# Node projection, degree counts and edge scores in one block, with flags stored by tile and the first 48 row gathers behind the scatters

## The edit

`embed_nodes` and `prepare_edges` become one function, `front`, whose main part is one block. x is loaded in ten pieces, and statistics are taken piece by piece. Each of 25 steps g projects two node tiles, transposes and scores edge chunk g and counts degrees of chunks 2g and 2g+1, while VectorE normalises for step g+2. Chunks 25 to 48 are transposed and scored after the counts; the scatters are released by the first edges' numbers. Edge attributes have four buffers, one-hots four slots (in the memory of `F`). `et` stays in memory, and its first-edge scatters read it there; it is stored once. The goes-on flags are turned into rows by tile (`CONTP`) and `attend` reads them from there. The gather slots lie in the memory that held x, and the gathers of the first three chunks are issued in `front`, behind the scatters. `ACC` is cleared by GpSimd in the gathering block and no longer by VectorE in the setup block.

```diff
+        with ExitStack() as early:
+            GX = sb(early, "GX", [128, max(NT * D, SL * UT * (D + H0))])
+            a_in = sem.gather("arows", SL)
+            with phase():
+                constants(nc, sem, ident, iota, below, ones, epsc)
+                front(nc, sb, ps, sem, sems, x, src, dst, edge_attr, W_fc, attn_h, attn_t, W_e, attn_e, GX, a_in, ident,
...
+            def _(sp):
...
+                load_x(1)
+                for c in range(ER):
+                    load(c)
+                    load_x(2 + c)
+                sp.wait_ge(v_zero, 1)
+                sp.dma_start(STARTD.rearrange("(p j) h -> p (j h)", j=ES), V[:, :]).then_inc(zero_in, 16)
+                for q in range(2 + ER, NX):
+                    load_x(q)
+                for g in range(NGR):
+                    if g > 0:
+                        load(g - 1 + ER)
+                    store(g)
+
+                sp.dma_start(ETD.rearrange("(p i) h -> p (i h)", i=NT), ETS[:, :]).then_inc(etd_out, 16)
...
+                sp.dma_start(CONTQ[:, :, :], CONTD.rearrange("(b q p) -> q b p", q=QB, p=EP)).then_inc(cq_in, 16)
+                load(n + 2)
+                sp.wait_ge(cq_in, 16)
+                cp = CONTP.rearrange("m (c j) -> m c j", j=EP)
+                for u in range(QB // UT):
+                    sp.dma_start(cp[:, u:NCH:QB // UT, :], CONTQ[u * UT:(u + 1) * UT, :, :]).then_inc(cont_out, 16)
...
+                for c in range(n + 3, NCH - 3):
+                    load(c)
+
+                sp.wait_ge(st, 16 * NT)
+                sp.dma_start(F[:, :], STARTD.rearrange("(p j) h -> p (j h)", j=ES)).then_inc(f_in, 16)
+                for c in range(NCH - 3, NCH):
+                    load(c)
...
+            def _(pool):
+                nc.gpsimd.memset(V[:, :], 0.0).then_inc(v_zero, 1)
+
+                pool.wait_ge(etd_out, 16)
+                pool.indirect_dma_start(C0[:, :], None, ETD[:, :],
+                                        bass.IndirectOffsetOnAxis(ap=DXI[:, 1:2], axis=0)).then_inc(c0_in, 16)
+
+                pool.wait_ge(zero_in, 16)
+                pool.wait_ge(first_ready, 1)
+                for i in range(NT):
+                    pool.indirect_dma_start(STARTD[:, :], bass.IndirectOffsetOnAxis(ap=FIRSTI[:, i:i + 1], axis=0),
+                                            ETS[:, i * H0:(i + 1) * H0], None,
+                                            bounds_check=EA - 1, oob_is_err=False).then_inc(st, 16)
+
+                for k in range(2):
+                    pool.wait_ge(stored[k], 32 * ((NGR + 1 - k) // 2))
+                pool.wait_ge(src_ready, 2)
+                for t in range(SL * UT):
+                    pool.indirect_dma_start(arow(GX, t // UT, t % UT), None, FT[:, :],
+                                            bass.IndirectOffsetOnAxis(ap=SRCT[:, t:t + 1], axis=0)
+                                            ).then_inc(a_in[t // UT], 16)
...
+                for g in range(NGR):
+                    turn_edges(g)
+                    count(2 * g)
+                    if g + 1 < NGR:
+                        turn(g + 1)
+                    if 2 * g + 1 < NCH:
+                        count(2 * g + 1)
+                    score(g)
+                    project(g)
...
+                late = NGR + 10
+                for c in range(NGR + 2, NCH):
+                    turn_edges(c)
...
+                    score(c)
...
+                for g in range(NGR):
+                    copy_edges(g)
+                    if g + 1 < NGR:
+                        copy_turned(g + 1)
+                    keep(g)
+                    rows(g)
...
+                for g in range(NGR):
+                    if g + 2 < NGR:
+                        if chunk_of(g + 2) > chunk_of(g + 1):
+                            spread(chunk_of(g + 2))
+                        norm(g + 2)
+                    for c in range(2 * g + 2, min(2 * g + 4, NCH)):
+                        onehots(c)
+                    if g + 3 < NGR and chunk_of(g + 3) > chunk_of(g + 2):
+                        stats(chunk_of(g + 3))
...
+                dve.wait_ge(v_ready, NCH)
+                for h in range(2):
+                    a = slice(h * HF * H0, (h + 1) * HF * H0)
+                    nc.vector.tensor_tensor(V[:, a], V[:, a], F[:, a], ALU.add).then_inc(parts_ready, 1)
...
-                cv = CONTD.rearrange("(c m j) -> m c j", m=UT, j=EP)
                 for h in range(H0):
-                    sp.dma_start(CONTU[h * UT:(h + 1) * UT, 0:NCH * EP].rearrange("m (c j) -> m c j", j=EP), cv).then_inc(ld, 16)
+                    sp.dma_start(CONTU[h * UT:(h + 1) * UT, 0:NCH * EP], CONTP[:, :]).then_inc(ld, 16)
...
-                nc.vector.memset(ACC[:, :], 0.0)
...
+                nc.gpsimd.memset(ACC[:, :], 0.0).then_inc(acc_zero, 1)
+                for t in range(SL * UT, ES):
                     c, m = divmod(t, UT)
-                    if m % WB == 0 and c >= SL:
+                    if m % WB == 0:
 
                         pool.wait_ge(g_free, c * WG + m // WB + 1)
```

More of the change, by code:

```diff
@@ L53, with arow @@
 PARTS = (slice(0, 112), slice(112, P))
+SL = 3
+def arow(GX, k, m):
+    return GX[:, (k * UT + m) * (D + H0):(k * UT + m + 1) * (D + H0)]
 def hold(eng, sem, value, pace):
@@ L253, in row_stats, with front @@
     nc.vector.bn_stats(ST[:, ds(i * 6, 6)], X[:, ds(i * D, D)])
-def embed_nodes(nc, sb, ps, sem, sems, pace, x, W_fc, attn_h, attn_t, X, ST, MEAN, RSTD, ident, epsc, FT, ETD):
-    x_in, w_in = sem("x_in"), sem("w_in")
+def front(nc, sb, ps, sem, sems, x, src, dst, edge_attr, W_fc, attn_h, attn_t, W_e, attn_e, GX, a_in, ident, iota, below,
+          epsc, FT, ETD, STARTD, PRED, CONTD, CONTP, RANKD, MEAN, RSTD, ST, DEG, RDEG, FIRSTI, RANKI, SRCT, RELT, GOES, BASEI):
+    C = 16
+    NCH = ES // C
+    WX = D + 2 * H0
+    NGR = NT // GT
+    XC = 5
+    NX = NT // XC
+    ER = 4
+    NQ = ES // QB
+    HF = ES // 2
     with ExitStack() as s:
-        W = sb(s, "Wext", [128, KD, D + 2 * H0])
+        X = GX[0:P, 0:NT * D]
+        W = sb(s, "Wext", [128, KD, WX])
         AH = sb(s, "AH", [128, D])
@@ L264, in embed_nodes @@
         TMP = sb(s, "Wtmp", [128, D])
+        WE = sb(s, "WE", [128, D])
+        AE = sb(s, "AE", [128, D])
+        VB = sb(s, "VB", [128, 2 * H0])
+        ZB = sb(s, "ZB", [128, 128], bf16)
+        MV = sb(s, "MVa", [P, NT, 2])
+        SD = sb(s, "SDa", [P, NT])
+        xn = [sb(s, f"xn{k}", [P, GT, D]) for k in range(2)]
+        xnT = [sb(s, f"xnT{k}", [128, GT * KD * P]) for k in range(2)]
+        row = [sb(s, f"row{k}", [P, GT, D + H0]) for k in range(2)]
+        ETS = sb(s, "ETS", [P, NT * H0])
@@ new lines, in front @@
+        V = sb(s, "V", [EP, ES * H0])
+        F = sb(s, "F", [EP, ES * H0])
+        DX = sb(s, "DX", [EP, ES + 2])
+        DXI = sb(s, "DXI", [EP, ES + 2], i32)
+        ebuf = [sb(s, f"ebuf{k}", [EP, C * DE]) for k in range(ER)]
+        eT = [sb(s, f"eT{k}", [128, C // 2 * EP]) for k in range(2)]
+        HS = 4
+        FB = F[:, :].bitcast(bf16)
+        hotA = [FB[:, k * C * P:(k + 1) * C * P].rearrange("p (c a) -> p c a", a=P) for k in range(HS)]
+        hotB = [FB[:, HS * C * P + k * C * NT:HS * C * P + (k + 1) * C * NT].rearrange("p (c b) -> p c b", b=NT)
+                for k in range(HS)]
@@ new lines, in front @@
+        QI = sb(s, "QI", [QB, NQ, EP], i32)
+        QF = sb(s, "QF", [QB, NQ, EP])
+        DA = sb(s, "DA", [EP, ES])
+        DB = sb(s, "DB", [EP, ES])
+        CONTQ = sb(s, "CONTQ", [QB, NQ, EP])
+        DT = sb(s, "DT", [NT, P])
+        INC = sb(s, "INC", [P, 2, NT])
+        NEQ = sb(s, "NEQ", [P, NT])
+        UN = sb(s, "UN", [P, NT])
+        TOT = sb(s, "TOT", [P, 2])
+        CONT = sb(s, "CONT", [EP, ES])
+        RK = sb(s, "RK", [EP, ES])
+        ONE = sb(s, "ONE", [EP, ES])
@@ new lines, in front @@
+        C0 = sb(s, "C0", [EP, H0])
+        OFF = sb(s, "OFF", [EP, 1])
+        TOTR = sb(s, "TOTR", [EP, 1])
+        RQ = QF
+        OFFQ = sb(s, "OFFQ", [QB, NQ])
+        NEXQ = sb(s, "NEXQ", [QB, NQ])
+        GQ = sb(s, "GQ", [QB, NQ, EP])
+        BASEF = sb(s, "BASEF", [1, ES])
+        pT = ps(s, "pT", [128, 512])
+        pF = [ps(s, f"pF{m}", [128, 512]) for m in range(GT)]
+        pE = [ps(s, f"pE{k}", [128, 512]) for k in range(2)]
+        pS = ps(s, "pS", [128, 512])
+        pH = ps(s, "pH", [128, 512])
@@ new lines, in _ @@
+                for c in range(NCH - 3, NCH):
+                    load(c)
+                pv = PRED.rearrange("(p j) h -> p (j h)", j=ES)
+                for h in range(2):
+                    a = slice(h * HF * H0, (h + 1) * HF * H0)
+                    sp.wait_ge(parts_ready, h + 1)
+                    sp.dma_start(pv[:, a], V[:, a]).then_inc(parts_out, 16)
+                sp.wait_ge(cont_out, 16 + 16 * (QB // UT))
+                sp.wait_ge(parts_out, 32)
+            @block.gpsimd
+            def _(pool):
[9 more added lines that the diff above has]
```

(212 more changed lines are left out.)

468 lines of the change are left out of this document (148 added, 320 removed).

## The program it belongs to

```python
feat = _layernorm(x)                                   # (6250, 256)
ft = (feat @ W_fc).reshape(N, H, D)                    # 8 heads of 32
eh = einsum('nhd,hd->nh', ft, attn_h)
et = einsum('nhd,hd->nh', ft, attn_t)
fe = (edge_attr @ W_e).reshape(-1, H, D)               # (100000, 64) @ (64, 256)
ee = einsum('ehd,hd->eh', fe, attn_e)
e = leaky_relu(eh[src] + ee + et[dst], negative_slope=0.2)
a = softmax of e over the edges of one dst
x = x + segment_sum(ft[src] * a[:, :, None], dst) + bias
```

## The kernel as it stood

| | before |
|---|---|
| median of 3 runs | 4054.32 us |
| profiled execution, its own time / span | 4057.75 / 4056.0 us |
| busy, of the span: TensorE, VectorE, ScalarE, GpSimd | 69%, 50%, 31%, 46% |
| mean granted TensorE clock, 1 being 2.4 GHz | 0.652 |
| chunk loop of `prepare_edges`, last product | 530.8 us |
| scatters of `et`, first to last | 540.6 to about 617 us |
| store of `PRED` issued | 649.9 us |
| setup block of `attend` | 661.3 to about 700 us |
| row gathers of `attend`, first and last | 701.0 and 1688.1 us |

### Profiler output for the unedited kernel

The page is one execution under the profiler, slowest core; times in us unless marked ns, Lnnn a source line. Parts: engine busy times, 40 slices in busy tenths (PEclk is TensorE's granted clock), DMA queues, the critical chain, the costliest instruction groups (busy, mean ns, idle before and its releaser), DMA issues. The chain is left out here.

```text
span 4056.0 us, 55218 instructions
## 1 busy us (share of the span) xinstructions
PE 2799.7 (69%) x12617; PEld 2342.5 (58%) x12617; DVE 2045.3 (50%) x6423; ACT 1248.6 (31%) x4529; POOL 1860.0 (46%) x1922
## 2 busy tenths in 40 slices
PE   3599920476777677620899958888888888167098
PEld 2499920466677666510677736666666667146087
DVE  3344413788888888834444453333333333552243
ACT  1111100344444544420233323333333333142022
POOL 0000051777777777526000017777777773700533
PEclk9755555677766877755888865656666667555555
DMA  3322215444444444252400023333333333500232
GB/s 93 105 74 76 72 26 106 111 112 111 112 112 112 111 111 113 74 142 61 109 0 0 0 84 106 105 106 106 105 106 105 106 106 114 101 8 0 72 111 62
DMA packets 290843, 349.33 MB, mean 86 GB/s; under 512 B 168657, under 2 KB 221929, under 8 KB 290103
## 3 DMA queue, kind: packets, MB, share of 16 engines
q0 software_dynamic: 100000, 235.17, 21.2%
q1 hardware_dynamic: 190616, 111.70, 11.7%
HBM read 289.53 MB, written 61.04 MB: 86 GB/s over the span
## 5 line engine op out<-in xcount | busy, mean ns | idle before, releaser
L1248 POOL DMA_INDIRECT Gb<-normed_rows,SRCT x784 | 742.4, 947 | 731.3 <-SPq L1240 492.7
L1268 PE MATMUL pAb<-HOTb,Gb 128*128 128x128 f32 x3136 | 833.9, 421 | 194.3 <-DMA Gb<-normed_rows,SRCT 114.9
L873 POOL DMA_INDIRECT G<-ft_rows,SRCT x784 | 749.4, 956 | 275.3 <-issue 231.9
L1268 PEld LDWEIGHTS pAb<-HOTb,Gb 128*128 128x128 f32 x3136 | 650.1, 292 | 378.2 <-DMA Gb<-normed_rows,SRCT 291.1
L1010 PE MATMUL apA<-AHOT,G 128*128 128x129 f32 x3136 | 589.7, 364 | 156.0 <-DVE G L1150 129.3
L1010 PEld LDWEIGHTS apA<-AHOT,G 128*128 128x128 f32 x3136 | 550.6, 272 | 197.2 <-DVE G L1150 154.2
L1310 DVE TENSOR_TENSOR ACC<-ACC,pAb 128x256 f32 x784 | 330.6, 422 | 642.6 <-PE pAb L1268 568.6
L939 ACT ACTIVATE ACC<-apA 128x254 f32 x784 | 301.1, 384 | 487.4 <-PE apA L1010 435.2
L1287 ACT ACTIVATE HOTb<-OFFb 128x1024 f32<-128x1024 f32 x98 | 103.6, 1057 | 607.3 <-PE pAb L1268 607.2
L640 POOL DMA_DIRECT2D ETS<-et_rows x1 | 0.8, 758 | 533.8 <-ACTq L637 533.8
L1283 ACT ACTIVATE OFFb<-iota,NRELb 128x128 f32<-128x128 f32 x784 | 239.6, 388 | 6.7
(11 more groups left out here) (366 smaller groups left out, 4555.1 us busy)
## 6 DMA issues: line engine op xcount, KB each, us to landing
ebuf<-in_edge_attr_dram SPq DMA_DIRECT2D x49, 448.0 KB
G<-ft_rows,SRCT POOLq DMA_INDIRECT x784
Gb<-normed_rows,SRCT POOLq DMA_INDIRECT x784, 2.7
X<-in_x_dram SPq DMA_DIRECT2D x2, 5600.0 KB
rows_by_expert<-PADT SPq DMA_DIRECT2D x1, 10360.0 KB, 40.8
sT<-rows_by_expert SPq DMA_DIRECT2D x80, 129.5 KB, 2.1
ft_rows<-row SPq DMA_DIRECT2D x25, 257.8 KB
sums_by_rank<-rrowa SPq DMA_DIRECT2D x49, 128.0 KB, 1.7
```

The source lines that it names most:

```text
L873: pool.indirect_dma_start(G[c % SL][:, m, :], None, FT[:, :], bass.IndirectOffsetOnAxis(ap=SRCT[:, t:t + 1], axis=0)).then_inc(g_in[c % SL ...
L1248: pool.indirect_dma_start(G[g % R][m][:, :], None, TABLE[:, :], bass.IndirectOffsetOnAxis(ap=SRCT[:, t:t + 1], axis=0)).then_inc(g_in[g % ...
L1268: last = nc.tensor.matmul(pA[b][:, o:o + EP], G[k][m][:, c * 128:(c + 1) * 128], HOT[k % 2][:, m, :], start=True, stop=True)
```

## Measured

The edit saved 6.9% of the run time.

The changed kernel took 3773.49 us (median of 8 runs, 3769.31 to 3782.54) against 4053.72 us of the kernel before: a ratio of 0.9309, 95% interval 0.9299 to 0.9319, or 280 us less. The forecast was 3852 us with a range from 3812 us: the direction held, the gain was larger.

The account below looks back on a forecast made before the run. TensorE at half clock was taken to bound the merged steps and GpSimd's gathers the attention; 162 us from an earlier gathers' block and 41 from early gathers gave 4054 - 162 - 41 = 3851, predicted as 3852 us, range 3812 to 3895.

Parts of the forecast that it names:

- The step that failed: Merged steps: each needs near 9 us of VectorE, about 14 of TensorE at half clock; TensorE limits, counts end near 335 us.
- Counts freed of half the scores: Front block: 24 of 49 chunks' transposes and scores leave the counts' path; late chunks take 6.3 us apiece, 150 in all.
- Which of the late streams binds: After the counts: scatters take at most 80 us and no longer bind; 24 late chunks do, 150 us, to about 490.
- Flags stored by tile: Setup before the attention: with the clearing moved to GpSimd, cut from 39 to about 28 us.
- Early gathers: Attention's gathers: 48 of 784 (60 us) run behind the scatters; about 20 us go to clearing and first slots; 41 us gained.
- The way to slower: Merged steps run their engines one after another (14 + 9 + 3 us, 25 times): kernel near 4195 us; slower 0.02.

## Review

### Why the forecast had the direction and missed the size

**The main cause of the gain.** The degree counts were ready at 237.8 us instead of 530.8, 293 us earlier. From there to the attention's setup the changed kernel took 37 us longer, since 24 chunks of scores had moved there, and the stages behind gave back some 20 us. Of the 293 us at least 67 are a higher clock, as the next paragraph shows. The rest goes with the merge, its earlier start and the chunks moved away; no run takes these apart.

**The main cause of the miss, shown.** TensorE's granted clock in the merged steps was 0.97, and the forecast had taken 0.50. The kernel before ran its chunk loop at 0.50 from 183 to 531 us, with TensorE recorded busy for 343 of those 348 us. Its chunks had, beside transposes, products that stream 16 columns (scores) and 50 (counts). In the changed kernel the same steps hold the projection's products of 272 columns, and the counts stream 125 columns because their operands changed places, a part of the change that the list ahead of the forecast does not name. With the projection cut to 16 columns (which leaves out most of its result) and the counts' operands put back, the merged steps ran at 0.50, the counts were ready at 305.0 us instead of 237.8 and the kernel took 3847.7 us instead of 3773.5, 74 us more with less work. Either edit alone keeps most of the gain: with only the counts' operands put back the kernel took 3781.7 us at 0.86, with only the projection narrowed 3780.5 us at 0.81. That the two edits bring the clock down is shown; by what property of the products they do it is not.

**The step that failed.** The forecast said that a merged step needs about 14 us of TensorE at half clock, and that TensorE therefore stays the limit. It took the clock of the chunk loop over to a block with other products in it, and left the exchange of the counts' operands out; in the kernel before that exchange alone was worth 43 us (4011.4 us). At the granted clock of 1.00 a step took TensorE 7.3 us back to back. The steps took 8.2 us on average, VectorE's old wait of 179.7 us for TensorE vanished, and VectorE (forecast near 9 us a step, busy for 7.3) became, as the waits read, the limit by a small margin. The counts were forecast for 335 us and came at 237.8.

**A second slip, hidden by the first.** 335 us, with a start at 30 us, leaves 12.2 us for each of 25 steps, and not the forecast's own 14. At 0.50 a step took 11.0 us with the projection cut to 16 columns, and an estimated 13.1 with the whole of it (3.97 us against 1.84). So at the clock that the forecast assumed, the counts would have come near 358 us and the kernel near 3900 us, by estimate, just above the range. That the kernel with both edits took 3847.7 us, so near the forecast of 3852, is therefore largely chance.

**Counts freed of half the scores: right.** 24 chunks moved behind the counts. A late chunk was forecast at 6.3 us, 150 in all; it took 6.3 us, 151 in all, at the lower clock and with a wait for ScalarE in each. From the counts to the attention's setup the forecast had 173 us, and 167.7 passed.

**Which of the late streams binds: right, by a small margin.** The forecast let the scatters and the 48 row gathers behind them hide under the late chunks. They do, with some 7 us to spare. With four products of 256 columns added to each of 22 late chunks, which lifted the clock, a late chunk took 4.3 us and the scores were stored 33 us earlier, and the kernel still took 3773.9 us: the last of the 48 early gathers was issued at 392.1 us, and the block ended only behind it.

**Flags stored by tile: too large.** The setup was forecast at about 28 us (30 in the forecast's sum) instead of 39 and took 36.2. VectorE still waited for the flags until 434.4 us, 29 us after their loads were first issued, against 31.7 us before.

**Early gathers: right in kind, too large.** The forecast gave 41 us to the attention block: 60 for the 48 gathers, less about 20 for the clearing of the sums and the first free slots. The block became 15.5 us shorter in the profiled execution, and 20 to 25 in four other kernels with the same attention. Without the early gathers the kernel took 3808.4 us, 35 us more, so they do give most of what was said of them. The mis-sized term is the 20 us: the block's first gather was issued 31.2 us after the block opened, 10.7 for the clearing, which had lain under the load of the flags on VectorE, and 20.5 for the first free slot; before it was 0.7 us. The rest, 5 to 15 us, is in other waits and in the time behind the last gather (95.5 us against 87.8), and was not followed further.

**The way to slower** (engines of a step one after another, 4195 us) did not come about: from 62 to 237 us TensorE was recorded busy for 168.7 and VectorE for 156.3 of 175 us.

The page "TensorE: Matmul & The Clock Gate" of the Trainium skill says in its Part 1, on the clock gate, that the throttled state is the default and that activity releases it. The late chunks agree, where added products brought the clock from 0.51 to 0.95. The chunk loop of the kernel before does not fit it as plainly: 0.50 throughout, with TensorE recorded busy for 343 of 348 us.

### What to carry to other kernels

A forecast for a stage that gets other products than it had must not take the old stage's granted clock: work out its length at both levels, and ask which engine is the limit at each. Here that would have given steps of about 13 us at one level and 7.3 at the other, where VectorE comes in as the limit. Look also at a change's small edits to TensorE's operands: in this loop, at 0.50 and recorded busy nearly all the time, exchanging which one-hot is loaded and which is streamed gave 43 us. When a stage ends in two streams that finish nearly together, here late scores and early gathers, shortening one is worth almost nothing until the other is moved too.

### What the runs showed of the hardware that was not expected

Adding work to TensorE shortened a stage: four products of 256 columns more in each of 22 chunks brought the chunk from 6.3 to 4.3 us, the clock from 0.51 to 0.95. In the kernel before, the exchange of which one-hot is loaded and which is streamed, the same arithmetic, took 43 us off (4011.4 us), with the clock switching between its two levels and the mean at 0.61. Left open is which property of the products the clock goes by: the edits here changed the streamed columns, the loaded columns and the time spent on each together.
